# Two cross-attention layers: layer 1's keys and values projected in eight groups inside the first eight steps

## The chip, the cores and the metric

The kernel runs on one core of a Trainium2 chip. The metric is the time of one execution on the device in microseconds, the median of several runs. Profiles are of one execution each, taken by the hardware profiler.

## What is computed

Two cross-attention layers in a row on `x` (2 x 2048 x 512), both with the same context (2 x 128 x 1024), 16 heads of 64. All in f32:

```python
def layer(x, ctx, mask_A, mask_B, Wq, Wk, Wv, Wo, bo, token_indices_A, token_indices_B):
    q, k, v = x @ Wq, ctx @ Wk, ctx @ Wv          # split in 16 heads of 64
    logits = einsum('bhqd,bhkd->bhqk', q, k) * 64 ** -0.5
    col_bias[:, token_indices_A] = -20 * (1 - mask_A)
    col_bias[:, token_indices_B] = -20 * (1 - mask_B)
    probs = softmax(logits + col_bias)
    return einsum('bhqk,bhkd->bhqd', probs, v) @ Wo + bo + x
x = layer(x, ctx, ..., L0 weights); x = layer(x, ctx, ..., L1 weights)
```

Keys and values of both layers depend on the context alone, so they can be made at any time before they are used.

## The kernel before

Everything is held transposed, features on the partitions. Each f32 operand of a projection is split into two fp32r parts, `hi` (a cast, on ScalarE) and `lo` (a subtract, on VectorE), and a product is three matmuls: hi x hi, lo x hi, hi x lo.

The prologue (L548 to L585) goes through 36 weight tiles of 128 x 1024 (512 KB), whose order stands in `TILES` (L184): per layer eight key tiles (24 matmuls of 256 columns each, L562, into banks 0 to 3) and eight value tiles (12 matmuls of 512 columns, L572, into banks 4 to 7), with the four tiles of layer 0's `Wq` put among them. A tile is loaded by SyncE (`w_load`, L243) into one of four stages, cast by ScalarE (L643), and subtracted by VectorE (L824); the split parts have four places, so tile w can be cast when tile w-4 has been used by TensorE (`w_used`). A load n waits until VectorE is done with tile n-4. Keys of each layer are scaled, split and stored to DRAM (`kh_d`, `kl_d`, L340), values are copied and stored to `v_d` (L672), and each is loaded again when its layer and batch come up (`load_k`, nine DMAs each time; `load_v`). TensorE puts the projections of steps 0 and 1, `logits_a(0)` and `turn_maxima(0)` among the last value tiles.

Then come 128 steps and 10 more that drain. Step k deals with a pair of heads of a chunk of 512 rows (8 pairs, 8 chunks, 2 layers). On TensorE a step is `logits_a(k+1)` (L473), `logits_b(k)` (L486), `probs_v(k-1)` (L506), every fourth step `denominators` (L515), half of `project_out(k-10)` (L524), `turn_maxima(k+1)` (L496), the other half, and `project_q(k+3)` (L455, twelve matmuls of 512 columns). Thus steps 0 to 9 have no output. While they last, the projections take turns between banks 0 and 1 (`q_bank`, `ALT` = 12); from then on bank 1 is `out_ps`.

In a step ScalarE does `q_hi(k+2)`, `exps(k)`, every eighth step `split_x`, `copy_o(k-1)`, `halves(k)`, `o_high(k-6)`; VectorE does `block_max(k+1)` (L804), `q_lo(k+2)` (L796), `full_max(k+1)`, `split_x`, `normalise(k-6)`, every fourth step `reciprocals` (L883), and `add_out`. GpSimd adds the folds (L956). SyncE issues, in order, `dup_q(k+2)`, `spread(k-5)` (the DMA bc<-rec, L386), `max_row(k+1)`, slices, and the loads of x and of the residual. Each queue is in order, and each operation waits for semaphores counted. Later weights (Wo of layer 0, Wq and Wo of layer 1) come in slices of 256 KB through `w_st` at the steps of `SPLIT_AT` (L197), are cast at L718 and subtracted at L902; layer 0's Wo slices stand in steps 2 to 9.

Of the kernel before, what the change touches and what calls it, by code (L numbers as in the profile page):

```python
# [12 lines left out]
P = 128  # L13
# [4 lines left out]
def two_cross_attentions(nc, xT, ctxT, masks, Wk, Wv, Wq0, Wq1, Wo, bo, idx, yT):  # L18
# [3 lines left out]
    INNER = Wk.shape[2]  # L22
# [33 lines left out]
    with ExitStack() as ctx:  # L56
# [41 lines left out]
        stage = [res[:, 0:2, :], res[:, 2:4, :], o_f[:, 0:2, :], o_f[:, 2:4, :]]  # L98
        stage = [s.rearrange("p a b -> p (a b)") for s in stage]
        s_hi = [o_hi[:, 2 * i:2 * i + 2, :].rearrange("p a b -> p (a b)") for i in range(4)]  # L100
        s_lo = [o_lo[:, 2 * i:2 * i + 2, :].rearrange("p a b -> p (a b)") for i in range(4)]
        k_hi = [w_st[:, m, :, :].rearrange("p a n -> p (a n)") for m in range(WBUF)] + [o_f[:, 5, :]]
        k_lo = [probs[:, m // 2, m % 2, :] for m in range(4)]
        v_s = [bc[:, :, :], fold[:, 2:4, :]]
# [7 lines left out]
        ext = o_f[:, 4, 0:LAYERS * T].rearrange("p (l t) -> p l t", l=LAYERS)  # L112
        MR = 2 * HW // P
        m_f = w_st[0:MR, 0, 0, :]
        m_hi, m_lo = (wo_hi[0:MR, 1, 0, i, :] for i in range(2))
# [9 lines left out]
        w_in = [sem(f"w_in{i}") for i in range(4)]  # L125
        w_hi_done = sem("w_hi_done")
        w_lo_done = sem("w_lo_done")
        w_used = sem("w_used")
        k_hi_done = sem("k_hi_done")
# [51 lines left out]
        KV = LAYERS * W_TILES  # L181
        K_STORES = 8

        TILES = []  # L184
        for n in range(KV):
            TILES.append((n // W_TILES, n % W_TILES))
            if n in (9, 13, 17, 21):
                TILES.append((None, (n - 9) // 4))
# [8 lines left out]
        SPLIT_AT = [n + 2 for n in range(8)] + [L1 - 10 + n for n in range(8)] + [L1 + 3 + n for n in range(8)]  # L197
# [20 lines left out]

        ALT = UNIT + AHEAD - 1

        def q_bank(k):
            return out_ps if k % 2 and k < ALT else q_ps

# [18 lines left out]
        def _(sp):  # L242
            def w_load(n):  # L243

                need(sp, w_lo_done, n - 3)
                l, w = TILES[n]
                kk = w % KTL
                src = Wq0[w * P:(w + 1) * P, :] if l is None else (Wk if w < KTL else Wv)[l, kk * P:(kk + 1) * P, :]
                sp.dma_start(stage[n % 4], src).then_inc(w_in[n % 4], 16)
# [23 lines left out]
            def load_k(c, half):  # L273
# [4 lines left out]
                sp.wait_ge(k_out, 16 * K_STORES * (l + 1))  # L278
# [11 lines left out]
            def load_v(c, half):  # L290
                need(sp, pv_done, PAIRS * (c - 1) + 4 * half + 4)
                sp.wait_ge(v_out, 16 * B * (c // NCH + 1))
                cs = slice(half * 512, (half + 1) * 512)
                sp.dma_start(v[:, cs], v_d[c // CPB, :, cs]).then_inc(v_in[half], 16)

            def load_res(c, t):

                if c == TOTAL - 1:
                    sp.wait_ge(x_lo_done, XT * TOTAL)
                else:  # L300
                    sp.wait_ge(w_lo_done, len(TILES))
                    need(sp, y_out[t], 16 * c)
                src, col = x_source(c)
                sp.dma_start(res_tile(c * PAIRS + t), src[t * P:(t + 1) * P, col:col + Q]).then_inc(r_in[t], 16)
# [8 lines left out]
            def load_slice(n):  # L313

                if n < WBUF:
                    sp.wait_ge(k_out, 16 * K_STORES * LAYERS)
# [3 lines left out]
            for n in range(4, len(TILES)):  # L320
                w_load(n)
                l, w = TILES[n]
                if n == 20:
# [11 lines left out]
                if l is not None and w in (W_TILES - 2, W_TILES - 1):  # L335

                    part, dst, split = (k_hi, kh_d, k_hi_done) if w == W_TILES - 2 else (k_lo, kl_d, k_lo_done)
                    for m in range(4):
                        sp.wait_ge(split, 4 * l + m + 1)
                        sp.dma_start(dst[l, :, 2 * m:2 * m + 2, :, :].rearrange("p m b t -> p (m b t)"), part[m])\  # L340
                          .then_inc(k_out, 16)
                if l == 1 and w == 3:

                    sp.wait_ge(ext_out, 16 * LAYERS)
                    sp.wait_ge(pool_c, POOL_CONSTS)
                    load_k(0, 0)
                if l == 1 and w == 6:

                    load_v(0, 0)
                    sp.wait_ge(sup_out, 16 * 4)  # L350
                    for buf in range(2):
                        load_sup(0, buf)
                if l == 1 and w == 9:
                    load_k(0, 1)
                if l == 1 and w == 11:
                    load_v(0, 1)
# [18 lines left out]
            def spread(k):  # L375
# [3 lines left out]
                if k < 2:  # L379
                    sp.wait_ge(v_out, 16 * B * LAYERS)  # L380
# [8 lines left out]
            dup_q(0)  # L389
            dup_q(1)  # L390
            max_row(0)
            for k in STEPS:
                if ok(k + 2):
                    dup_q(k + 2)
# [7 lines left out]
                c, s = k // PAIRS, k % PAIRS  # L402
                if k + 2 in SLICE_OF:
# [30 lines left out]
        def _(pe):  # L434
            def project_q(k):
# [3 lines left out]
                if k < 2:  # L439
                    pe.wait_ge(k_lo_done, 4 * LAYERS)  # L440
# [4 lines left out]
                before = k - 2 if k <= ALT else k - 1  # L445
# [13 lines left out]
            def logits_a(k):  # L459
# [9 lines left out]
                if k == 1:  # L469
                    pe.wait_ge(v_done, 4 * LAYERS)  # L470
# [27 lines left out]
            def probs_v(k):  # L498
                c, i = k // PAIRS, k % PAIRS
                if c % CPB == 0 and i % 4 == 0:  # L500
                    pe.wait_ge(v_in[i // 4], 16 * (c // CPB + 1))
# [27 lines left out]
            def before_out(u):  # L529
# [3 lines left out]
                if u == 0:  # L533
                    pe.wait_ge(qhi_done, 2 * ALT)
                    pe.wait_ge(qlo_done, 2 * ALT)
# [12 lines left out]
            for l in range(LAYERS):  # L548
                for w in range(W_TILES):
                    n, kk, sl = l * W_TILES + w, w % KTL, w % 4  # L550
                    if not l and w < KTL and w % 2 == 0:
                        pe.wait_ge(c_lo_done, w // 2 + 1)

                    pe.wait_ge(w_lo_done, TILES.index((l, w)) + 1)
                    parts = ((s_hi[sl], c_hi), (s_lo[sl], c_hi), (s_hi[sl], c_lo))
                    if w < KTL:
                        if w == 0 and l:

                            pe.wait_ge(k_lo_done, 4 * l)
                        for m in range(PAIRS):  # L560
                            for i, (wt, cx) in enumerate(parts):
                                mm = pe.matmul(banks[m // 2][:, (m % 2) * BT:(m % 2 + 1) * BT],  # L562
                                               wt[:, m * P:(m + 1) * P], cx[:, kk, :],
                                               start=(kk == 0 and i == 0 and m % 2 == 0),
                                               stop=(kk == KTL - 1 and i == 2), skip_group_check=True)
                    else:
                        if w == KTL and l:
                            pe.wait_ge(v_done, 4 * l)
                        for b in range(B):
                            for nh in range(2):  # L570
                                for i, (wt, cx) in enumerate(parts):
                                    mm = pe.matmul(banks[4 + 2 * b + nh][:, :], cx[:, kk, b * T:(b + 1) * T],  # L572
                                                   wt[:, nh * 512:(nh + 1) * 512],
                                                   start=(kk == 0 and i == 0), stop=(kk == KTL - 1 and i == 2))
                    mm.then_inc(w_used, 1)
                    if l == 1 and w == KTL + 3:
                        project_q(0)
                    if l == 1 and w == KTL + 4:
                        project_q(1)
                    if l == 1 and w == KTL + 5:  # L580
                        pe.wait_ge(consts, DVE_CONSTS)
                        pe.wait_ge(pool_c, POOL_CONSTS)
                        logits_a(0)
                    if l == 1 and w == KTL + 6:
                        turn_maxima(0)  # L585
            project_q(2)

            for k in STEPS:
# [5 lines left out]
                if ok(k - 1):  # L594
                    probs_v(k - 1)
                    if k % 4 == 0:
                        denominators(k // 4 - 1)
                if u >= 0:
                    before_out(u)
                    project_out(u, (0, 1))  # L600
                if ok(k + 1):
                    turn_maxima(k + 1)
                if u >= 0:
# [6 lines left out]
        def _(act):  # L610
# [23 lines left out]
            for n, (l, w) in enumerate(TILES):  # L634
                sl = n % 4
# [3 lines left out]
                act.wait_ge(w_in[sl], 16 * (n // 4 + 1))  # L639
                if l is not None:  # L640

                    need(act, w_used, l * W_TILES + w - 3)
# [3 lines left out]
                if l == 1 and w == 6:  # L646
                    split_x(0)
                if l is not None and w == KTL + 3:

                    act.wait_ge(w_used, l * W_TILES + KTL)  # L650
                    if l:
                        act.wait_ge(k_out, 16 * K_STORES * l)
                    for m in range(4):
                        nc.scalar.mul(k_hi[m].bitcast(F32R), banks[m][:, :], SCALE).then_inc(k_hi_done, 1)
                if n == len(TILES) - 1:

                    q_hi(0)
                    q_hi(1)
                if (l, w) == (1, 3) or n == len(TILES) - 1:

                    lv = int(w != 3)
                    act.wait_ge(w_used, (lv + 1) * W_TILES)
                    if lv:
                        act.wait_ge(v_out, 16 * B * lv)
                    else:

                        act.wait_ge(consts, DVE_CONSTS)
                    for m in (2, 3):
# [335 lines left out]
```

## Time and profile before

| | us |
|---|---|
| median of 3 runs | 1162.33 (1159.89 to 1162.47) |
| profiled execution | 1166.67 |
| its span, first to last instruction | 1164.9 |
| TensorE busy in the span | 1126.1 |
| VectorE, ScalarE, GpSimd busy | 793.4, 680.6, 560.7 |

Busy time is the sum of what an engine executes; weight loads of TensorE (PEld) run beside its matmuls. The granted clock is the share of full speed that TensorE was given: 1.00 is 2.4 GHz and 0.50 is 1.2 GHz. "Idle before" an instruction is the time in which its engine did nothing, with what released it. The chain follows the work that ended last back to what it waited for. A DMA's landing time runs from its issue to its completion.

### The profile page before, as it was taken

Reading aid. Unit: us, or ns where it says so; the run is one execution under the profiler, and the core shown is the slowest. Engines: PE = TensorE matmul, PEld = TensorE weight load, DVE = VectorE, ACT = ScalarE, POOL = GpSimd, SP = SyncE. Lnnn points to the kernel's source line nnn. Section 1 sums busy time; section 2 is a strip of 40 time slices with the busy share of each in tenths; the row PEclk is TensorE's granted clock in tenths of the full one; section 3 lists DMA queues with packets and bytes.
Section 4 is the critical chain, followed back from the end, with each engine's and each line's share of the span. In section 5 each row is a group of like instructions: output and inputs, shape, how many; then the busy total and the mean of one; then the engine's idle time right before and its main releaser. Section 6 shows DMA issues by size and latency. Waiting matters only on the chain.

```text
span 1164.9 us, 16953 instructions
## 1 busy us (share of the span) xinstructions
PE 1126.1 (97%) x5056; PEld 784.0 (67%) x5056; DVE 793.4 (68%) x1098; ACT 680.6 (58%) x1166; POOL 560.7 (48%) x400
## 2 busy tenths in 40 slices
PE   6988989999999999999999999999999999999988
PEld 6886645766666666676666666667666666666657
DVE  7654587677676666767776776777676767667764
ACT  4443686656565566656665665656665656656551
POOL 2000355645545464555555466555454554655552
PEclk9998999999999999999999999999999999999999
DMA  7995455363555546364655655353546455453633
GB/s 254 310 273 170 139 126 133 78 153 77 150 140 132 136 98 155 68 168 98 187 142 145 169 129 145 82 156 84 148 121 176 104 121 127 98 146 79 159 74 100
DMA packets 94761, 161.66 MB, mean 139 GB/s; under 512 B 18512, under 2 KB 34000, under 8 KB 94672
## 3 DMA queue, kind: packets, MB, share of 16 engines
q1 hardware_dynamic: 93696, 158.42, 53.1%
q10 hardware_dynamic: 912, 2.12, 0.5%
q8 instruction: 43, 0.70, 0.2%
q14 instruction: 46, 0.38, 0.1%
q0 software_dynamic: 64, 0.03, 0.0%
HBM read 69.75 MB, written 23.13 MB: 80 GB/s over the span
## 4 chain that ended last, share of the span: by engine, by line
PE 89%; DMA 4%; DVE 2%; issue 2%; SPq 1%; ACT 1%; POOL 1%; DVEq 0%; ACTq 0%; POOLq 0%
PE bank L524 31%; PE bank L455 29%; PE bank L506 10%; PE bank L473 5%; PE bank L486 5%; PE bank L515 3%; PE bank L572 3%; PE bank L562 3%; DMA o_f<-Wk 2%; PE bank L496 1%; DMA qa<-qa 1%; SPq L287 1%; DMA v_d<-fold 1%; DVE o_lo L824 0%; DMA res<-Wk 0%
## 5 line engine op out<-in xcount | busy, mean ns | idle before, releaser
L956 POOL TENSOR_TENSOR fold<-fold,probs 64x512 f32<-64x512 f32 x256 | 380.9, 1488 | 535.5 <-ACT fold L694 517.1
L625 ACT CAST qa<-bank 64x512 fp32r<-64x512 f32 x256 | 148.7, 581 | 209.6 <-PE bank L455 206.5
L804 DVE TRANSPOSE_TENSOR_REDUCE mred<-bank 128x16 f32<-128x512 f32 x256 | 167.7, 693 | 145.5 <-PE bank L473 144.9
L524 PE MATMUL bank<-o_hi,wo_hi 128*128 128x512 f32 x512 | 224.0, 438 | 2.3 <-DVE res L891 1.8
L524 PE MATMUL bank<-o_lo,wo_hi 128*128 128x512 f32 x512 | 201.4, 393 | 0.0
L524 PE MATMUL bank<-o_hi,wo_lo 128*128 128x512 f32 x512 | 200.4, 391 | 0.0
L963 POOL TENSOR_TENSOR o_lo<-o_f,o_hi 128x512 fp32r<-128x512 f32 x128 | 170.6, 1333 | 27.9 <-ACT o_hi L708 10.6
L524 PEld LDWEIGHTS bank<-o_hi,wo_hi 128*128 128x128 f32 x512 | 96.1, 188 | 128.1 <-issue 74.6
L796 DVE TENSOR_TENSOR qb<-bank,qa 64x512 fp32r<-64x512 f32 x256 | 171.4, 669 | 14.2 <-ACT qa L625 9.9
L708 ACT CAST o_hi<-o_f 128x512 fp32r<-128x512 f32 x128 | 79.5, 621 | 155.8 <-DVE o_f L876 155.4
L694 ACT COPY fold<-probs 64x512 f32<-64x512 f32 x256 | 158.5, 619 | 10.5 <-PE bank L515 5.0
L455 PE MATMUL bank<-x_hi,wq_hi 128*128 128x512 f32 x512 | 141.1, 396 | 5.2 <-issue 5.1
L683 ACT ACTIVATE probs<-bank 128x512 f32<-128x512 f32 x256 | 138.9, 595 | 10.7 <-PE bank L486 7.3
L506 PE MATMUL bank<-probs,v 128*64 128x512 f32 x512 | 139.0, 621 | 0.0
L455 PE MATMUL bank<-x_lo,wq_hi 128*128 128x512 f32 x512 | 138.5, 392 | 0.1
L455 PE MATMUL bank<-x_hi,wq_lo 128*128 128x512 f32 x512 | 138.5, 393 | 0.0
L876 DVE TENSOR_TENSOR o_f<-o_f,bc 128x512 f32<-128x512 f32 x126 | 130.7, 1037 | 0.5 <-DMA bc<-rec 0.5
L883 DVE RECIPROCAL rec<-bank 128x512 f32<-128x512 f32 x32 | 107.4, 3357 | 22.2 <-DMA bc<-rec 21.6
L455 PEld LDWEIGHTS bank<-x_hi,wq_hi 128*128 128x128 f32 x512 | 95.9, 189 | 27.3 <-issue 5.7
L455 PEld LDWEIGHTS bank<-x_hi,wq_lo 128*128 128x128 f32 x512 | 97.1, 190 | 21.2
L455 PEld LDWEIGHTS bank<-x_lo,wq_hi 128*128 128x128 f32 x512 | 97.1, 190 | 21.0 <-DVE x_lo L789 0.6
L524 PEld LDWEIGHTS bank<-o_lo,wo_hi 128*128 128x128 f32 x512 | 96.1, 188 | 22.5
(86 smaller groups left out, 1200.2 us busy)
## 6 DMA issues: line engine op xcount, KB each, us to landing
bc<-rec SPq DMA_DIRECT2D x126, 256.0 KB, 3.6
qa<-qa SPq DMA_DIRECT2D x128, 128.0 KB, 2.2
qb<-qa SPq DMA_DIRECT2D x128, 128.0 KB, 2.3
x_f<-x_d SPq DMA_DIRECT2D x36, 256.0 KB, 3.2
x_f<-xT SPq DMA_DIRECT2D x32, 256.0 KB, 3.3
res<-xT SPq DMA_DIRECT2D x32, 256.0 KB, 3.6
x_d<-res SPq DMA_DIRECT2D x32, 256.0 KB, 3.4
res<-x_d SPq DMA_DIRECT2D x28, 256.0 KB, 3.4
```

Source lines behind the costliest of these rows:

```text
L455: mm = pe.matmul(q_bank(k)[:, :], wt[:, i, t, :], xx[:, t, :], start=(n == 0), stop=(n == 3 * XT - 1))
L506: mm = pe.matmul(pv_ps[h * D:(h + 1) * D, :], v[:, hd * D:(hd + 1) * D], probs[:, k % 2, h, :], start=True, stop=True)
L524: mm = pe.matmul(out_bank(u)[:, :], wt[:, hf, t, kk, :], oo[:, 4 * hf + kk, :], start=(kk == 0 and n == 0), stop=(kk == 3 and n == 2))
L625: nc.scalar.copy(qa[0:D, buf, h, :], q_bank(k)[h * D:(h + 1) * D, :]).then_inc(qhi_done, 1)
L683: nc.scalar.activation(probs[:, k % 2, h, :], lg_ps[k % 2][h][:, :], ACT.Exp).then_inc(p_done, 1)
L694: nc.scalar.copy(fold[h * D:(h + 1) * D, k % 4, :], probs[(1 - h) * D:(2 - h) * D, k % 2, h, :])\
L796: nc.vector.tensor_tensor(qb[0:D, buf, h, :], q_bank(k)[h * D:(h + 1) * D, :], qa[0:D, buf, h, :], ALU.subtract).then_inc(qlo_done, 1)
L804: nc.vector.tensor_reduce(mred[:, buf, 16 * h:16 * h + 16], lg_ps[buf][h][:, :].rearrange("p (b q) -> p b q", q=32), AX_X, ALU.max, apply_ ...
L876: nc.vector.tensor_tensor(o_f[:, k % OBUF, :], o_f[:, k % OBUF, :], by, ALU.mult).then_inc(on_done, 1)
L883: nc.vector.reciprocal(rec[:, :], sum_ps[:, :]).then_inc(rec_done, 1)
L956: nc.gpsimd.tensor_tensor(fold[at, k % 4, :], fold[at, k % 4, :], probs[at, k % 2, h, :], ALU.add).then_inc(fold_done, 1)
L963: nc.gpsimd.tensor_tensor(o_lo[:, i, :], o_f[:, k % OBUF, :], o_hi[:, i, :], ALU.subtract).then_inc(o_done, 1)
```

## The change

Layer 1's keys and values leave the prologue. Their weights are laid out in DRAM, when the inputs are packed, as eight groups of 256 output columns, 1 MB each (8 KB on each partition), and step k for k below 8 projects group k: four groups of keys, then four of values, each 48 matmuls of 256 columns into bank 1 (`out_ps`), half of them ahead of `turn_maxima(k+1)` and half behind. So bank 1 is taken, and only project_q(1) still uses it. A group's load goes to `g_f` (the space of `res`), is asked for at the head of the step before (`load_group(k+1)`) once the last group has been subtracted, is cast by one instruction of 2048 columns on ScalarE and subtracted by one on VectorE, into two pairs of places. The result is scaled, split and stored (keys), or copied and stored (values), one step later. The prologue keeps 20 tiles, the Wq tiles now behind key tiles 4 to 7, with six stages in place of four. Values of the first batch stay in `v`, with no way through DRAM. Layer 0's Wo slices move to steps 8 to 15. The residual's first loads wait for the last group's split.

```diff
-        stage = [res[:, 0:2, :], res[:, 2:4, :], o_f[:, 0:2, :], o_f[:, 2:4, :]]
-        stage = [s.rearrange("p a b -> p (a b)") for s in stage]
+        stage = [o_f[:, 0:2, :], o_f[:, 2:4, :], res[:, 0:2, :], res[:, 2:4, :], o_f[:, 4:6, :]]
+        stage = [s.rearrange("p a b -> p (a b)") for s in stage] + [v[:, :]]
+        NST = len(stage)
...
+        GROUPS = 8
...
-        for n in range(KV):
-            TILES.append((n // W_TILES, n % W_TILES))
-            if n in (9, 13, 17, 21):
-                TILES.append((None, (n - 9) // 4))
+        for w in range(W_TILES):
+            TILES.append((0, w))
+            if w in (4, 5, 6, 7):
+                TILES.append((None, w - 4))
...
-        SPLIT_AT = [n + 2 for n in range(8)] + [L1 - 10 + n for n in range(8)] + [L1 + 3 + n for n in range(8)]
+        SPLIT_AT = [n + 8 for n in range(8)] + [L1 - 10 + n for n in range(8)] + [L1 + 3 + n for n in range(8)]
...
-            return out_ps if k % 2 and k < ALT else q_ps
+            return out_ps if k == 1 else q_ps
...
-                need(sp, w_lo_done, n - 3)
+                need(sp, w_lo_done, n - NST + 1)
...
+            def load_group(g):
+
+                if g == 0:
+                    sp.wait_ge(w_lo_done, 16)
+                need(sp, g_lo_done, g)
+                sp.dma_start(g_f, (Wk1 if g < 4 else Wv1)[g % 4, :, :, :].rearrange("p k n -> p (k n)")).then_inc(g_in, 16)
...
+            load_group(0)
+            load_k(0, 0)
...
             for k in STEPS:
+                if k + 1 < GROUPS:
+                    load_group(k + 1)
                 if ok(k + 2):
                     dup_q(k + 2)
...
+                if 0 < k <= GROUPS:
+                    store_group(k - 1)
...
-                before = k - 2 if k <= ALT else k - 1
+                before = k - 1 if k > 2 else k - 2
...
+            def project_group(g, kks):
+                hi, lo = g_hi[g % 2], g_lo[g % 2]
+                pe.wait_ge(g_lo_done, g + 1)
...
+                need(pe, g_kept, g)
+                for kk in kks:
+                    for half in range(2):
...
+                        for i, (wt, cx) in enumerate(((hi, c_hi), (lo, c_hi), (hi, c_lo))):
...
+                if k < GROUPS:
+                    project_group(k, range(0, 4))
                 if u >= 0:
                     before_out(u)
                     project_out(u, (0, 1))
                 if ok(k + 1):
                     turn_maxima(k + 1)
+                if k < GROUPS:
+                    project_group(k, range(4, 8))
...
                 if ok(k - 1):
                     copy_o(k - 1)
+                if k + 1 < GROUPS:
+                    group_high(k + 1)
                 if ok(k):
                     halves(k)
                 if ok(k - NORM):
                     o_high(k - NORM)
+                if k < GROUPS:
+                    group_keep(k)
...
+                if k + 1 < GROUPS:
+                    group_low(k + 1)
                 if ok(k - NORM):
                     normalise(k - NORM)
                 if k > 0 and k <= LAST and k % 4 == 0:
                     reciprocals(k // 4 - 1)
+                if k < GROUPS:
+                    group_keep(k)
```

## Rows read from the trace of the kernel before

**Rows 1.** The page's part 1: busy us, share of the span, instructions.

```profile
PE 1126.1 (97%) x5056; PEld 784.0 (67%) x5056; DVE 793.4 (68%) x1098; ACT 680.6 (58%) x1166; POOL 560.7 (48%) x400
```

**Rows 2.** The chain in order of time: start us, us, what.

```profile
121.37 2.73 PE bank L455 x12
...
129.21 0.45 PE bank L473 x2
...
134.21 0.45 PE bank L473 x2
...
168.99 0.45 PE bank L473 x2
...
171.84 1.00 PE bank L515 x8
...
180.75 4.40 PE bank L455 x12
185.14 0.49 PE bank L473 x2
...
217.16 0.45 PE bank L473 x2
...
224.90 0.45 PE bank L473 x2
```

**Rows 3.** Table of stretches: start:end us, length, busy per engine, clock, DMA share, GB/s.

```profile
9.14:14.30 5.16, 5.16 (x24) 5.16 (x25) 4.11 (x5) 4.18 (x5) 0.00 (x0) 1.00 1.04 397
14.40:34.70 20.30, 20.30 (x170) 20.30 (x170) 16.09 (x30) 8.30 (x8) 0.00 (x0) 1.00 0.68 218
34.70:56.35 21.65, 21.65 (x98) 17.88 (x97) 13.70 (x16) 11.21 (x13) 1.14 (x2) 1.00 0.98 338
102.00:107.20 5.20, 5.12 (x13) 4.08 (x14) 0.00 (x0) 0.00 (x1) 0.00 (x0) 0.56 0.00 0
129.21:134.21 5.00, 5.00 (x22) 3.20 (x22) 2.85 (x5) 3.96 (x7) 2.18 (x3) 1.00 0.56 154
217.16:224.90 7.74, 7.74 (x35) 5.40 (x34) 4.31 (x8) 4.76 (x9) 5.81 (x5) 1.00 0.34 71
```

The engines stand in the order TensorE, its weight loads, VectorE, ScalarE, GpSimd.

**Rows 4.** Waits of TensorE in the whole span: us in total, times, longest us.

```profile
PE bank L562 <- DVE o_lo L824: 13.6, 3, 9.1
...
PE bank L455 <- issue: 5.1, 1, 5.1
...
PE bank L524 <- DVE res L891: 1.8, 4, 0.6
```

**Rows 5.** Timeline of steps 8 and 9: start us, us, operation, [idle before <-releaser].

```profile
175.21 3.36 DVE L883 RECIPROCAL rec<-bank 128x512 f32<-128x512 f32 x1 [1.24 <-DMA bc<-rec]
...
178.49 0.63 DVE L902 TENSOR_TENSOR wo_lo<-w_st,wo_hi 128x512 fp32r<-128x512 f32 x1
...
180.25 1.37 DVE L796 TENSOR_TENSOR qb<-bank,qa 64x512 fp32r<-64x512 f32 x2
180.48 0.27 PE L496 MATMUL bank<-ident,mred 128*32 128x128 f32 x1 [2.74 <-DVE mred L804]
```

**Rows 6.** Groups of instructions by line: busy us, mean ns, idle before.

```profile
L562 PEld LDWEIGHTS bank<-wo_lo,o_hi 128*128 128x128 f32 x128 | 26.4, 206 | 0.0
...
L824 DVE TENSOR_TENSOR o_lo<-o_f,o_hi 128x1024 fp32r<-128x1024 f32 x16 | 19.6, 1225 | 21.9 <-ACT o_hi L643 21.8
...
L643 ACT CAST o_hi<-o_f 128x1024 fp32r<-128x1024 f32 x16 | 16.8, 1050 | 29.6 <-DMA o_f<-Wk 14.6 <-DMA o_f<-Wv 8.9 <-PE bank L562 4.5
```

**Rows 7.** Timeline of SyncE's queue, first and last issues of a load_k.

```profile
54.44 0.35 SPq L280 DMA_DIRECT2D ka<-ext_d  x1
...
58.61 1.08 SPq L287 DMA_DIRECT2D kb<-kl_d  x2
```

**Rows 8.** DMA issues: count, KB each, median us to landing.

```profile
yT<-x_f SPq DMA_DIRECT2D x4, 256.0 KB, 2.0
```

**Rows 9.** The instructions on tensor Wk: its loads' landing times.

```profile
DMA to landing us min/median/max: 3.9/6.8/9.4
```

## What the change does to the time

> **What bounds the kernel now.** I read the busy line of the page, then the chain of work in order of time, the table of stretches, the waits of TensorE, and the timelines of steps 8 and 9. TensorE is busy 1126.1 us, 97% of the span [rows 1], so a change that leaves its work alone can win only its idle stretches and those at half clock. A step with an output lasts 224.90 - 217.16 = 7.74 us, and TensorE is busy in all of it [rows 2, 3]; behind 193 us that is the pattern to the end. So the whole question is when step 10, the first with an output, begins: before, at 185.14 us [rows 2].
>
> Ahead of it lie three things. TensorE starts at 9.14 us and does layer 0's keys and values to 56.35 with no stop: 24 matmuls in the first 5.16 us, then 170 in 20.30, then value tiles, busy 21.65 of 21.65 us [rows 3]. Layer 1's tiles then wait for loads: three waits at L562 sum to 13.6 us with the opening 9.1, so 4.5 in two, and one of 5.1 us stands ahead of a projection [rows 4], behind which the granted clock is 0.56 and twelve matmuls need 5.1 us in place of 2.73 [rows 2, 3]. Last, ten steps without outputs: the early ones take 134.21 - 129.21 = 5.00 us, but 8 and 9 together 185.14 - 168.99 = 16.15 [rows 2], because VectorE is late: its reciprocal starts at 175.21, 6.2 us into step 8, released by the transfer to bc [rows 5].
>
> **Prologue.** 20 tiles remain of 36. Layer 0's tiles are TensorE's own pace now, and I let them stay so; the work that this hides is the four Wq tiles, which move among key tiles 4 to 7. A tile costs ScalarE 1.05 and VectorE 1.23 us [rows 6], a pair 2.5 on VectorE beside 2.9 of TensorE (24 matmuls of 0.12); its index and mask work comes on top, some 5 us over the four, and VectorE is about 6 us ahead when it begins. Bytes: 11 tiles and the context, 6.8 MB, are due at 28 us, 243 GB/s, where the trace moved 397 and 338 in the dense stretches [rows 3]. So six tiles in flight cover it and I charge nothing; without that cover a late tile costs up to its own length, 2.7 to 2.9 us.
>
> Layer 0's tiles thus end at 56.35 plus what is put among them. project_q(0) waits for all 20 splits, and the last tile's can start only when tile 11 is used: cast 1.05, subtract 1.23 and semaphores, a gap of 2.5 us. Three projections of 2.73 and logits_a(0) with the turn, 0.6, follow: 56.35 + 2.5 + 8.2 + 0.6 = 67.6 us. SyncE's key stores, twice the nine issues of load_k (54.44 to 59.7, 5.3 us [rows 7]) and dup_q(1) are over near 61.5, and the value banks are copied by about 66.7; both lie under this.
>
> **Steps 0 to 7.** Each takes in a group, 48 matmuls of 256 columns. At 170 in 20.30 us they start 0.12 us apart [rows 3]: 5.76 us. The value form is new (context stationary, 256 weight columns moving). Lower bound: half of a 512-column one, 21.65/98/2 = 0.11. Upper: the weight load of 206 ns [rows 6], should it not hide behind so short a matmul, which over 192 matmuls adds 16.5 us. It hides entirely in the key form, the nearest row with the same load and the same columns, so I take 0.12.
>
> The Trainium skill, page "TensorE: Matmul & The Clock Gate", section "Back-to-back issue gap", gives columns over clock plus a small constant, 109 ns for 256 columns; the eight groups would cost 4.2 us less by it. The row has 120 ns, and the sum goes by the row.
>
> Step 0 has no probs_v: logits twice 0.90, group 5.76, turn 0.27 [rows 5], projection 2.73: 9.7, so step 1 starts at 77.3 us; before, at 129.21. Steps 1 to 7 are 5.00 + 5.76 = 10.76 each, 75.3 in all, and step 4 adds the denominators, 1.00 [rows 2]. Step 8 starts at 153.6; before, at 168.99.
>
> What else is in such a step: in 5.00 us of step 1, VectorE is busy 2.85 and ScalarE 3.96 [rows 3]. A group adds a cast and a subtract of 2048 columns, at most two of 1024, 2.10 and 2.46, and about 0.6 and 0.7 to keep the result. With a reciprocal, or a split of x, they come near 10 us once each: under 10.76. The one projection bank left for k above 2 is drained 3.2 us into a step and wanted 8 us in. TensorE's new wait for a group's split stands ahead of the turn and the next projection, and the split is due 1.9 us into the step. The new waits on SyncE (load at the head, stores one step late) stand ahead of dup_q(k+2), which has a whole step to spare.
>
> The group's own loop could be slower than the step: one landing buffer, so load, cast, subtract, next load. Cast, subtract, semaphores and issue are about 4.5 us. No load of 1 MB is in the trace. From below: 256 KB land in 2.0 us in idle queues [rows 8], and the other 768 KB at 397 GB/s add 2.0, so 4.0. From above: 9.4, the longest 512 KB key tile [rows 9], queued behind three others. The loop is 8.5 to 13.9 us and equals the step at a landing of 6.3. A group's load finds the queues nearly free, nearest to rows 8: I take 5.0 to 5.5 and no cost. The first loads have some 4 us in hand besides.
>
> The Trainium skill, page "DMA: Bandwidth & Descriptors", section "Bandwidth", has 6.15 us for 1 MB (issued from GpSimd). By that the loop is level with the step and the cost 0 to 2 us. This speaks against the change.
>
> **Steps 8 and 9** have neither group nor output, and now one bank. Step 8: 3.3 us to the turn, by when the bank is drained, then 2.73, so 6.0. In step 9 the old stall stays: the reciprocal starts 6.2 us after step 8's start again, takes 3.36, then slice and block maximum, and q_lo is over at 180.25 + 1.37 = 181.6 [rows 5], 12.7 us after it. Only then is the bank free; before, the second bank let the projection go at 180.75. Then 2.73 us, and the half clock behind over 3.5 us of idleness: 4.40 in place of 2.73 was the price there [rows 2], 2.35 the one behind the wait of 5.1 us; I take 2.0. Together 17.4 against 16.15. Step 10 begins at 153.6 + 17.4 = 171.0.
>
> **Behind step 10** layer 0's output slices stand in steps 8 to 15, beside outputs, in place of 2 to 9: 0.63 us each on VectorE [rows 5], which is busy 4.31 of 7.74 there [rows 3]. Step 12 has a reciprocal too, step 13 a split of x, some 18 us in 16.5. Cost 0 to 2; I take 0.6, since all of TensorE's waits for res, layer 1's steps with slices included, are 1.8 us [rows 4].
>
> **Sum.** 185.14 - 171.0 = 14.1, less 0.6: 13.5 us. The profiled execution took 1166.67 with a span of 1164.9; after: span 1151.4, 1153.2 in all. It lay 4.3 above the median of the runs, 1162.33, so the median after is 1148.8 us.
>
> **Rivals.** (a) The load loop is the bound: landing in 7 to 8 us makes 11.5 to 12.5 a step, less 4 in hand: 2 to 8 lost, 1151 to 1157. For it: key tiles land in 6.8 in the median [rows 9]; against: those were queued. Chance 0.16. (b) The 2.5 us gap brings the half clock too, as an idle stretch of 2.74 us did in step 9 [rows 5]: 1.7 to 2.4 us, 1151. Against: TensorE is denser around it. 0.24. (c) Two or three value tiles late after all, with a cold stretch: 4 to 6 us, 1153 to 1155. 0.08. (d) The change does not do what it says: groups stall in the steps as tiles did ahead of them. Behind the opening wait, idle and cold time up to 185 us is some 23 us, of which 10 or more would have to come back: 1159 to 1165. 0.07. (e) Slower: the same loop with a landing of 9.4. TensorE idles in each step and runs partly at half clock, 13.9 + 2 against 10.76, over 5 us in seven steps, 36 less 4: 1181. It passes the kernel before once the loop is over 13.2 us, a landing of 8.7. 0.05. (f) Better: no half clock in step 9, slices free, value groups at 0.11: 1145 to 1147. 0.12. The forecast's own case, 1147.5 to 1150.5: 0.28.
>
> **How the numbers follow.** Predicted is the sum, 1148.8. The range goes from (f) over (b) and (c) to nearly all of (a): 1145 to 1156.5. About 0.3%, 3.5 us, is what a measurement of this kernel can tell from no change: faster (below 1158.8) 0.88, within 0.07, slower 0.05.
>
> **What would show it.** Right: step 1 near 77 us, steps of 10.8, step 8 at 154, step 10 at 171, then 7.74. Wrong: the group's matmuls waiting for VectorE's split and that for its load (a, e); a clock below 1.00 at 48 to 53 us (b); waits of TensorE ahead of 45 us (c); group steps long with no load behind them, which no rival prices. The forecast fails first if 1 MB lands later than 6.3 us.

## The result, and the profile after

The changed kernel took 1156.59 us in the median of 7 runs (1154.39 to 1159.35), the kernel before 1162.33 (7 runs, 1159.63 to 1164.88): a ratio of 0.9953, 95% interval 0.9933 to 0.9972, so 5.5 us faster, 3.3 to 7.8. That is under half of the 13.5 us forecast, and 0.1 us outside the range. The profiled executions, though, stand 12.3 us apart: span 1152.6 after, 1164.9 before.

The chain of work of the changed kernel in order of time (start us, us, what). L510 is `logits_a`, whose first matmul opens a step; L492 is `project_q`; L523 is `logits_b`, L543 `probs_v`, L533 `turn_maxima`, L624 a value tile of layer 0; L598 and L601 are the key and value groups:

```profile
45.17 3.23 issue
48.40 4.55 PE bank L492 x12
...
79.39 0.45 PE bank L510 x2
79.84 0.45 PE bank L523 x2
80.30 1.01 PE bank L543 x4
81.30 3.07 PE bank L598 x24
84.37 0.11 PE bank L533
84.48 2.87 PE bank L598 x24
87.35 2.75 PE bank L492 x12
90.10 0.45 PE bank L510 x2
...
125.11 3.07 PE bank L601 x24
128.18 0.11 PE bank L533
128.29 2.87 PE bank L601 x24
...
155.32 0.45 PE bank L510 x2
...
169.41 5.42 PE bank L492 x12
174.83 0.47 PE bank L510 x2
```

Step 1 starts at 79.39 us, step 8 at 155.32, step 10 at 174.83, where [rows 2] have 129.21, 168.99 and 185.14. Steps with a group are 90.10 - 79.39 = 10.71 us, and the value form (L601) goes at the pace of the key form (L598). The lead is 49.8 us at step 1, 13.7 at step 8, 10.3 at step 10. TensorE's waits up to 190 us (us in total, times, longest), beside [rows 4]:

```profile
PE bank L616 <- DVE o_lo L893: 7.5, 1, 7.5
PE bank L533 <- DVE mred L873: 4.7, 1, 4.7
PE bank L492 <- issue: 3.2, 1, 3.2
PE bank L624 <- DVE o_lo L893: 1.7, 1, 1.7
PE bank L492 <- DVE qb L865: 0.9, 1, 0.9
```

None is at a group. Steps 8 and 9 (start us, us, operation, idle before), beside [rows 5]:

```profile
157.82 0.61 SPq L418 DMA_DIRECT2D bc<-rec  x1
...
161.89 3.36 DVE L963 RECIPROCAL rec<-bank 128x512 f32<-128x512 f32 x1 [2.54 <-DMA bc<-rec]
165.17 1.57 DVE L982 TENSOR_TENSOR wo_lo<-w_st,wo_hi 128x512 fp32r<-128x512 f32 x1
...
166.66 1.30 DVE L873 TRANSPOSE_TENSOR_REDUCE mred<-bank 128x16 f32<-128x512 f32 x2
167.90 1.37 DVE L865 TENSOR_TENSOR qb<-bank,qa 64x512 fp32r<-64x512 f32 x2
...
168.11 0.37 PE L533 MATMUL bank<-ident,mred 128*32 128x128 f32 x1 [4.68 <-DVE mred L873]
169.41 1.19 PE L492 MATMUL bank<-x_hi,wq_hi 128*128 128x512 f32 x2 [0.93 <-DVE qb L865]
```

The reader sees the stall of the old step 9, only longer: the reciprocal waits for the transfer to bc, the slice's subtract is 1.57 us here in place of 0.63 (the cause of that was not tried), TensorE idles 4.68 and 0.93, and twelve projection matmuls then take 5.42, at a granted clock of 0.52.

### The profile page after: what moved, and what is told of

It is laid out like the page before. It is cut to its first block, busy times and chain, and to the rows that moved or that the text cites. A ratio compares the mean times of both kernels' runs of the same rounds, so it can differ in the third digit from the quotient of the medians.

```text
span 1152.6 us, 17128 instructions
## 1 busy us (share of the span) xinstructions
PE 1121.6 (97%) x5152; PEld 787.0 (68%) x5152; DVE 795.5 (69%) x1092; ACT 677.5 (59%) x1156; POOL 572.7 (50%) x400
## 4 chain that ended last, share of the span: by engine, by line
PE 91%; DMA 3%; SPq 2%; DVE 2%; issue 2%; ACT 0%; POOL 0%; DVEq 0%; POOLq 0%
PE bank L561 31%; PE bank L492 29%; PE bank L543 10%; PE bank L510 5%; PE bank L523 5%; PE bank L552 3%; PE bank L601 2%; PE bank L598 2%; PE bank L624 2%; DMA qa<-qa 1%; PE bank L533 1%; SPq L305 1%; DMA o_f<-Wk 1%; DMA o_f<-Wv 1%; DVE o_lo L893 0%
## 5 line engine op out<-in xcount | busy, mean ns | idle before, releaser
L1040 POOL TENSOR_TENSOR fold<-fold,probs 64x512 f32<-64x512 f32 x256 | 391.7, 1530 | 506.0 <-ACT fold L759 487.6
L492 PE MATMUL bank<-x_hi,wq_hi 128*128 128x512 f32 x512 | 140.6, 397 | 4.2 <-issue 3.2
L492 PE MATMUL bank<-x_hi,wq_lo 128*128 128x512 f32 x512 | 138.4, 393 | 0.0
L543 PE MATMUL bank<-probs,v 128*64 128x512 f32 x512 | 138.1, 618 | 0.0
L492 PE MATMUL bank<-x_lo,wq_hi 128*128 128x512 f32 x512 | 137.6, 391 | 0.0
L492 PEld LDWEIGHTS bank<-x_hi,wq_hi 128*128 128x128 f32 x512 | 96.4, 190 | 25.7 <-issue 4.8
L492 PEld LDWEIGHTS bank<-x_hi,wq_lo 128*128 128x128 f32 x512 | 97.3, 190 | 21.3
L492 PEld LDWEIGHTS bank<-x_lo,wq_hi 128*128 128x128 f32 x512 | 96.8, 189 | 20.3
```

Of the source, the lines that this page charges most:

```text
L492: mm = pe.matmul(q_bank(k)[:, :], wt[:, i, t, :], xx[:, t, :], start=(n == 0), stop=(n == 3 * XT - 1))
L543: mm = pe.matmul(pv_ps[h * D:(h + 1) * D, :], v[:, hd * D:(hd + 1) * D], probs[:, k % 2, h, :], start=True, stop=True)
L1040: nc.gpsimd.tensor_tensor(fold[at, k % 4, :], fold[at, k % 4, :], probs[at, k % 2, h, :], ALU.add).then_inc(fold_done, 1)
```

## The experiments

Theory A, after the result: the working of the changed kernel was nearly right, but the profiled execution of the kernel before was slower than its usual one, so part of the gain was never there. Theory B, its rival: the profile was usual, and the runs differ behind step 10. And three places of the changed kernel hold what is left: the gap ahead of project_q(0), the first value tile, steps 8 and 9.

**Both kernels once more, unchanged.**

> The kernel before, unchanged, profiled again. The profiled pair puts the change at 12.3 us of span (1164.9 to 1152.6), the medians at 5.7 (1162.33 to 1156.59). Theory A: the profiled execution of the kernel before was a slow draw, by waits for loads and half-clock stretches in its prologue whose length differs from run to run; then another profile has a span of 1158 to 1162, and step 10 (first matmul of logits_a(11)) starts at 178 to 183 us in place of 185.1. Theory B: the prologue is the same each time and the difference lies in the later steps; then step 10 starts within 1 us of 185.1 and the steps behind it take less than the 979.8 us of the first profile.

> The changed kernel, unchanged, profiled again. Theory A: its spread comes from the same places but they are fewer: step 10 starts at 174 to 178 us, median about 1156.5. Theory B: step 10 starts within 1 us of 174.8 and the rest of the span, 977.8 us in the first profile, differs by as much as the runs do (5 us).

Medians 1162.85 (12 runs, 1161.62 to 1166.61) and 1156.26 (9 runs, 1152.75 to 1160.60); the kernel before, measured once more beside the first four experiments, had 1163.06 (20 runs), and the ratio of the changed one to it is 0.9946 (0.9928 to 0.9964), 6.3 us. Spans of the profiles: 1160.1 and 1152.9. The chain of the kernel before:

```profile
127.15 0.45 PE bank L473 x2
...
166.94 0.45 PE bank L473 x2
...
181.61 0.46 PE bank L473 x2
```

and its waits in the first 230 us:

```profile
PE bank L562 <- DVE o_lo L824: 11.7, 3, 7.7
PE bank L455 <- issue: 5.7, 1, 5.7
PE bank L496 <- DVE mred L804: 4.8, 4, 2.8
```

Step 10 starts at 181.61 in place of 185.14. The opening wait is 7.7 us in place of 9.1, and in step 9 the same 2.8 us wait was followed by no half clock (no projection there over 2.9 us; in [rows 2] 4.40). Behind step 10 the span has 978.5 us here and 979.8 in the first profile. So 3.5 of 4.8 us lie ahead of step 10: theory A for the kernel before. Of the 3.5, 1.5 are the opening wait, 0.6 lie in the rest of the prologue and 1.5 in step 9. The changed kernel, again:

```profile
78.44 0.45 PE bank L510 x2
...
154.36 0.45 PE bank L510 x2
...
168.46 5.33 PE bank L492 x12
173.79 0.47 PE bank L510 x2
```

That pair has the changed kernel 7.8 us ahead at step 10 and 7.2 at the end, where the medians have 6.6. Step 10 at 173.79 is 1.0 us earlier than in the first profile, and the rest of the span 1.3 longer, so for the changed kernel neither expectation quite came true (174 to 178, or within 1 us of 174.8). Its chain also holds these two lines:

```profile
45.81 3.20 issue
49.01 3.00 PE bank L492 x12
```

The gap ahead of project_q(0) is 3.20 us here and 3.23 in the first profile; behind it the projection took 3.00 us here and 4.55 there. The granted clock behind the gap was 1.00 here, and in the first profile (start:end, length, busy per engine, clock, DMA share, GB/s):

```profile
48.40:53.00 4.60, 4.60 (x13) 3.70 (x14) 0.00 (x0) 0.01 (x1) 0.00 (x0) 0.63 0.70 207
```

One gap of one kernel brings the half clock in one execution and none in another. How much of the spread between runs is time at half clock can be read from the mean granted clock of each run. Of the 48 runs of the kernel before that were measured beside the experiments, the six with a mean clock of 0.997 took 1158.44 to 1161.41 us, and the seven with 0.991 took 1164.30 to 1168.49. The means of the two lie 6.5 us apart, and a microsecond at half clock takes half a microsecond off the mean and costs as much, so 0.006 of 1160 us, 7.0, is what half clock cost the longer seven more (an estimate from these figures); where in the kernel it falls there, the profiles show only in part. Both profiles of the changed kernel lie below its medians (1154.39 and 1154.72, of 1152.75 to 1160.60), so what its longer executions lose is not shown. The later steps differ by 1.3 us between the profiles of either kernel.

**The gap ahead of project_q(0).**

```diff
                 if k == 0:
-                    pe.wait_ge(w_lo_done, len(TILES))
+                    pe.wait_ge(w_lo_done, TILES.index((None, 3)) + 1)
```

> The changed kernel with one wait narrowed: project_q(0) waits for the four Wq tiles' splits alone (w_lo_done 12) and no longer for the last value tile's. Theory 1: the gap of 3.2 us ahead of it and the half clock behind it (4.55 us in place of 2.73) both go: 5 us less, step 1 at 74 us, median about 1151.5. Theory 2: the wait only moves, to the value tile V4 behind project_q(0) or to V7, as splits come late anyway: less than 2 us.

1151.91 us (1149.34 to 1154.76), ratio to the kernel before 0.9908 (0.9886 to 0.9931): 4.4 us under the changed kernel's 1156.26, measured beside it. Step 1 starts at 75.94, 2.5 to 3.5 us earlier than in the two profiles. The gap's 3.2 us are gone and no wait took its place but one of 0.8 for the copy of q. Theory 1, with a little less than the full 5.

**The groups two steps later**, so that steps 8 and 9 have them:

```diff
+        G0 = 2
-        SPLIT_AT = [n + 8 for n in range(8)] + [L1 - 10 + n for n in range(8)] + [L1 + 3 + n for n in range(8)]
+        SPLIT_AT = [n + 9 for n in range(8)] + [L1 - 10 + n for n in range(8)] + [L1 + 3 + n for n in range(8)]
-            return out_ps if k == 1 else q_ps
+            return out_ps if k in (1, 3) else q_ps
-                if k < GROUPS:
-                    project_group(k, range(0, 4))
+                if 0 <= k - G0 < GROUPS:
+                    project_group(k - G0, range(0, 4))
...
```

(and the same shift for the other half, the loads, casts, subtracts, results and stores; slices 2 to 7 are loaded one step ahead in place of two).

> The changed kernel with the eight groups in steps 2 to 9 in place of 0 to 7 (steps 0 and 1 use two projection banks, layer 0's output slices move one step on). If the stall and the half clock of steps 8 and 9 (19.5 us where TensorE has 11 us of work) come from steps that have too little TensorE work to hide the chain spread(3), reciprocal, block maximum, q_lo, they go: 7 to 8 us less at step 10, median about 1149. Rival: the chain stalls TensorE wherever it stands, because the group waits for its split or its bank behind the reciprocal: less than 2 us, or slower.

1153.19 us (1148.15 to 1156.38), ratio 0.9916 (0.9893 to 0.9940), 3.1 us under the changed kernel. The interval overlaps that of the changed kernel a little; the same move on top of the two others, below, gives 3.0. The chain:

```profile
71.06 0.47 PE bank L513 x2
...
148.57 0.45 PE bank L513 x2
...
160.26 0.45 PE bank L513 x2
...
171.83 0.45 PE bank L513 x2
```

From step 0 to step 10 it takes 171.83 - 71.06 = 100.8 us, the changed kernel 173.79 - 68.94 = 104.9 (first profile: 69.89 to 174.83, 104.9). So the place is real, 4.1 us and not the 7 to 8 expected: step 9 still takes 11.6, with 0.8 us of waiting for the group's bank behind the reciprocal, and step 1, without a group, takes 6.0. And 981.0 us follow step 10, where the changed kernel has 977.8 and 979.1, with 4.0 us of waits for the copy of q in place of 3.3 and 2.8; the cause is open.

**The second bank, alone, for project_q(11).**

```diff
-            return out_ps if k == 1 else q_ps
+            return out_ps if k in (1, 11) else q_ps
```

(with the waits for g_kept, and for q's drain before the first output, that this needs).

> The changed kernel with the second projection bank given back for project_q(11) alone (bank 1 is free in steps 8 and 9), so that project_q(12) need not wait for q_lo(11). Steps 8 and 9 took 19.5 us there against 14.7 to 16.1 in the kernel before. If the missing bank makes the difference, project_q(12) starts right behind turn_maxima(10), 1.2 us earlier, and the half clock behind it is shorter: 1.2 to 2 us less. If it is the reciprocal and the slice that make it, which both kernels have, the gain is 0.9 us or less, and most of the 4 us stays.

1154.70 us (1152.55 to 1158.59), ratio 0.9931 (0.9905 to 0.9957): 1.6 us under the changed kernel by the medians, and not clear of noise. In its profile steps 8 and 9 take 174.21 - 156.93 = 17.3 us, 2.2 less than the 19.5 and 19.4 of the changed kernel, and the projection starts right behind the turn:

```profile
166.84 1.41 DVE wo_lo L986
168.25 1.23 DVE mred L877 x2
169.48 0.14 issue
169.62 0.37 PE bank L535
169.99 4.22 PE bank L494 x12
```

Of the 2.2 us, 1.0 is the earlier start (13.1 us into the two steps in place of 14.1) and 1.2 the shorter stretch at half clock (4.22 in place of 5.42). The second part may be luck in part: behind the same wait of 4.6 us, kernels that keep one bank took 5.14, 4.52 and 4.31 too (e_no_gap_sup_later, e_no_gap, e_four_stages). The rest of the stall stands: the chain to the block maximum, which both kernels have.

**A load that lands later.**

```diff
+                sp.dma_start(dump[g, :, :], (Wk1 if g < 4 else Wv1)[g % 4, :, :, :].rearrange("p k n -> p (k n)")).then_inc(dumped, 16)
                 sp.dma_start(g_f, (Wk1 if g < 4 else Wv1)[g % 4, :, :, :].rearrange("p k n -> p (k n)")).then_inc(g_in, 16)
```

> The changed kernel with a copy of each 1 MB group within DRAM issued right ahead of the group's load, so that the load lands later. A group's load landed 4.8 to 7.4 us after its issue; the load, cast and subtract loop was level with the 10.7 us step without stalling TensorE. My working: the copy puts 2.6 to 5 us on the landing, the loop is 12.5 to 15 us, less about 4 us in hand; steps 2 to 7 stretch, 8 to 25 us slower than the changed kernel. Rival: the loop has more slack than that (casts wait for TensorE's order, not for the load): under 3 us slower.

1181.24 us (1178.11 to 1184.14), ratio 1.0156 (1.0122 to 1.0191), 25 us slower than the changed kernel and at the upper end of the 8 to 25 expected. Landing times of the groups' loads, 60 to 160 us, in the changed kernel:

```profile
DMA to landing us min/median/max: 4.8/5.6/7.4
```

and here:

```profile
DMA to landing us min/median/max: 8.4/8.9/10.7
```

The casts say what they waited for (idle before, releaser):

```profile
92.76 1.90 ACT L722 CAST wo_hi<-res 128x2048 fp32r<-128x2048 f32 x1 [8.10 <-DMA res<-Wk]
...
107.06 1.91 ACT L722 CAST o_hi<-res 128x2048 fp32r<-128x2048 f32 x1 [7.84 <-DMA res<-Wk]
```

14.3 us lie between the two: 8.9 of load by the median, 0.6 for the issue of the added copy, and 4.8 of cast, subtract and hand-over, against the 4.5 I had put. With 4.8 the loop reaches the 10.7 us step at a landing of 5.9, not 6.3, so the changed kernel with 5.6 is just inside. Where TensorE loses the time (us in total, times, longest):

```profile
PE bank L602 <- DVE w_st L931: 6.5, 3, 2.4
PE bank L556 <- POOL fold L1044: 2.8, 1, 2.8
```

L602 is a key group, and it does not wait for its own split: it waits for bank 1, which VectorE empties by L931 behind the next group's subtract in its queue. At 80.13 us that subtract starts, released by the late cast, at 82.34 the copy, and at 83.17 the group. Half clock comes on top: the mean granted clock is 0.990 here and 0.996 in the changed kernel. So rival (e) had the mechanism, a late load that makes the kernel slower than the one before; its crossing at a landing of 8.7 fits, but one run at 8.9, 18 us slower than the kernel before, doesn't place it.

**SyncE's queue, on top of e_no_gap.**

```diff
-                if n == 8:
+                if n == 14:
 
                     sp.wait_ge(consts, BIAS_STEPS)
```

> The kernel of e_no_gap with one more move: SyncE's wait for the bias rows and its four stores to sup_d stand behind load 14 and no longer behind load 8, where they held the queue until 18.75 and 21.1 us (loads 9 to 14 then went out in a burst, the cast of Wq tile 2 waited 3.9 us and the first value tile came 1.5 us late). Theory: loads go out as their stages come free, the wait of TensorE for the first value tile (1.5 us) goes, step 1 about 1.5 us earlier than in e_no_gap, median about 1150.4. Rival: the queues are full in that stretch anyway (323 GB/s on the mean), the value tile comes as late: no change.

1148.92 us (1147.49 to 1149.84), ratio 0.9879 (0.9853 to 0.9905). No wait at a value tile is left ahead of 190 us, and step 1 starts at 73.12, 2.8 us earlier than in e_no_gap. That is more than the 1.5 expected: the wait is 1.5 of it, the key tiles end 0.6 us sooner counted from TensorE's start, and the value tiles and the copy of q give 0.3 each. In the changed kernel SyncE stood here:

```profile
13.94 0.33 SPq L264 DMA_DIRECT2D res<-Wk  x1
18.75 2.31 SPq L356 DMA_DIRECT2D sup_d<-bc  x4
21.11 0.42 SPq L264 DMA_DIRECT2D res<-Wq  x1
```

Seven microseconds pass between two weight loads. So that value tile was late because of a wait in SyncE's queue, not for want of bandwidth.

**All three.**

> The narrowed wait (alone 4.3 us faster than the changed kernel by the medians), the later sup stores, and the groups in steps 2 to 9 (alone 3.1 us faster) together. If the three are separate places they add: median about 1147.5, 1.3% under the kernel before. Rival: without the gap the first loads of groups or the half clocks fall elsewhere and half of it is given back: about 1150.

1145.92 us (1144.29 to 1147.53), ratio 0.9853 (0.9826 to 0.9879): 1.5% under the kernel before, more than the 1147.5 expected. The three places add: 4.4 us for the gap, 3.0 more for the queue, 3.1 for the groups alone, and 10.3 together. Step 10 starts at 163.02. In the stretch of the groups little is left to win, TensorE is busy 100.75 of 103.00 us (start:end, length, busy per engine, clock, DMA share, GB/s):

```profile
60.00:163.00 103.00, 100.75 (x626) 81.63 (x625) 67.00 (x79) 60.74 (x91) 42.65 (x24) 1.00 0.58 172
```

**Four stages in place of six.**

```diff
-        stage = [s.rearrange("p a b -> p (a b)") for s in stage] + [v[:, :]]
+        stage = [s.rearrange("p a b -> p (a b)") for s in stage][:4]
...
                 if g == 0:
-                    sp.wait_ge(w_lo_done, 16)
+                    sp.wait_ge(w_lo_done, 20)
```

> The changed kernel with four landing places for weight tiles in place of six (load n waits for split n-4; the first group's load then waits for all 20 splits). If six in flight is what lets the 20 tiles keep up with TensorE, loads come late again: TensorE waits for tiles before 45 us by 3 to 6 us more, median 1159 to 1162. If the tiles were late in the kernel before only because of layer 1's share of loads and stores, four places do: within 1.5 us of the changed kernel's 1156.4.

1156.73 us (1155.34 to 1159.25), ratio 0.9945 (0.9923 to 0.9966). By the medians the same as with six; its wait at the value tile is 1.7 us too. Its one profile has step 10 at 176.24, with an opening wait of 8.2 and a new wait of 2.0 us for the copy of q. Six tiles in flight bring nothing that the medians show.

**The slices' move alone, in the kernel before.**

```diff
-        SPLIT_AT = [n + 2 for n in range(8)] + [L1 - 10 + n for n in range(8)] + [L1 + 3 + n for n in range(8)]
+        SPLIT_AT = [n + 8 for n in range(8)] + [L1 - 10 + n for n in range(8)] + [L1 + 3 + n for n in range(8)]
```

> The kernel before with layer 0's output slices in steps 8 to 15 in place of 2 to 9, nothing else. Steps 4 to 7 took 24.8 us there, where TensorE has 21. If the slices' subtracts made those waits, they shorten by 1 to 3 us and the median is 1160 to 1162.5. If the reciprocal and the split of x make them, nothing moves; if the slices cost beside outputs what I put at 0.6 and it is more, it is slower by up to 2 us.

1163.90 us (1161.57 to 1168.05), ratio 1.0003 (0.9985 to 1.0022). In this profile steps 4 to 7 take 23.8 us in place of 24.8, but 8 and 9 together 17.3 in place of 14.7 and 16.15 (a wait of 3.4 us, and 5.21 us for the projection behind it). So the slices made 1.0 of the 3.8 us that steps 4 to 7 took beyond TensorE's 21, the rest has other causes, and the move by itself is neutral.

## Why the forecast missed, point by point

Two steps failed: the baseline that the gain was taken from, and the times of the prologue and of steps 8 and 9 after the change, which are the larger part.

- **Time of step 10 before, 185.14 us: the baseline.** The sum took the one profiled execution as the kernel's usual course, and then subtracted the whole gain from the median of the runs. That execution lay 4.3 us above the median, which the prediction says, and drew nothing from it. The second profile has 181.61. Of these 3.5 us, 1.5 are the opening wait (9.14 in place of 7.68), which the forecast carried into its 171.0 as well, so they take nothing from its gain. The other 2.1 do: 0.6 in the prologue and 1.5 for the half clock in step 9.
- **Prologue, 67.6 us, step 1 at 77.3: too short by 2.1 and 1.1 us** (79.39, 78.44), and by 3.7 and 2.7 when each is counted from TensorE's first matmul (9.14 in the forecast, 7.53 and 7.54 here). The prediction charged nothing for late tiles, and the first value tile was 1.7 and 1.4 late, a small case of rival (c), with another cause than the one I gave. The gap was 3.2 and not 2.5, as VectorE had two splits of value tiles to do, not one. And the half clock of rival (b) came in the first profile, 1.8, and hardly in the second, 0.3. The gap's wait was needed only for the Wq tiles; the experiment that narrows it gives 4.4 us.
- **Group steps of 10.76 us: right** (10.71), as was 0.12 us for the value form. The 109 ns that the Trainium skill's formula gives for a matmul of 256 columns by itself ("TensorE: Matmul & The Clock Gate", "Back-to-back issue gap") would make a group 5.2 us, an estimate. The trace has 3.07 and 2.87 for its halves, 5.9, so it doesn't agree.
- **Load loop: right that it costs nothing, with less room than I gave it.** Landing 5.6 us in the median, forecast 5.0 to 5.5; cast, subtract and hand-over 4.8 (in e_load_behind), forecast 4.5. The Trainium skill's 6.15 us for 1 MB ("DMA: Bandwidth & Descriptors", "Bandwidth"), measured on another path, is 0.55 above the trace's median; my own figure was 0.1 to 0.6 below it.
- **Steps 8 and 9, 17.4 us: mis-sized, 19.5 and 19.4.** The mechanism was right, the stall of step 9 with the one bank behind it. The bank came free 14.0 us into the two steps in place of 12.7: the transfer to bc 0.4 later, the slice's subtract 1.57 for 0.63. The twelve matmuls took 5.42 in place of 4.7. I had the lost bank at 1.3 us with its colder clock; giving it back was worth 2.2 in a profile and 1.6 by the medians.
- **Behind step 10, 0.6 us: within the scatter.** 979.1 after against 978.5 before in the second pair, but 977.8 against 979.8 in the first. The term can't be told from these.
- **Data in the prologue, "six tiles in flight cover it": not for that reason.** Four do as well; what made a tile late was a wait ahead of it in SyncE's queue.

Together, counted from TensorE's first matmul: the forecast had 14.1 us at step 10, the second pair has 7.7. Of what is missing, some 6.4, the baseline made 2.1 and the changed kernel's own terms 4.4 (2.7 up to step 1, 2.0 in steps 8 and 9, less 0.4 in the group steps). With 0.1 of opening wait on one side and 0.6 behind step 10 on the other, that is the 7.2 of the spans; the medians have 5.7 and 6.6.

The forecast for the profiled execution, 1153.2 us, came within 1.2 and 1.5 of the two that were profiled (1154.39 and 1154.72). That nearness is luck. The opening wait was 1.6 shorter than the one carried over, without which step 10 would have come 5.4 and 4.4 late in place of 3.8 and 2.8; and the part behind step 10, forecast at 980.4, was 2.6 and 1.3 shorter.

## What to carry to other kernels

Work moved under a stretch that TensorE fills is worth the idle and half-clock time that it leaves behind, and that part is a draw: size it from more than one execution, and where the profiled one is above the median, take the gap out of the idle and half-clock stretches before summing. Then charge the changed kernel its own such stretches as well; here they were the larger miss. Look at each wait that such a move leaves behind for what it really needs (here four tiles of twenty), and at what stands in the load queue ahead of each load. Put the moved work where the engine has too little to do, here steps 8 and 9 and not 0 and 1.

## What the runs showed of the hardware that I had not expected

A gap of 3.2 us in TensorE's work, at the same place ahead of project_q(0), was followed by twelve matmuls in 4.55, 4.36 and 4.57 us at a granted clock of 0.63 to 0.65 in three executions (the changed kernel, e_groups_late, e_load_behind), and in 3.00 and 2.83 us at 1.00 in two (e_after_again, e_four_stages); 2.73 is the time at full speed. A wait of 2.7 to 2.8 us in step 9 of the kernel before was followed by 4.40 us once (0.61) and by 2.86 once (1.00). So half clock behind a gap of this size is neither sure nor excluded.

Behind the wait of 4.5 to 4.7 us in step 9 of the changed kernel and its variants it came in all seven executions that have it (the changed kernel twice, e_no_gap, e_no_gap_sup_later, e_four_stages, e_two_banks, e_load_behind), but its price was not fixed: the twelve matmuls took 4.22 to 5.42 us at a granted clock of 0.67 to 0.52.
